# Re-partitioning the products by the bases with transfers inside SBUF instead of a round trip through DRAM

## The chip, the cores and the metric

The kernel runs on one core of a Trainium2 chip. The metric is the device time in microseconds (us) of one execution; the figure for the kernel before is the median of three timed runs. A profile of one further execution gives the trace from which all rows below are read. The engines are named as in the profile: PE (matmul), PEld (its weight loads), DVE (vector), ACT (scalar), POOL (GpSimd) and SP, which here only issues transfers.

## What is computed

Four graph layers follow each other on 6,250 nodes of 256 features, each with a residual and a layer norm. The change touches the last one, a relational layer with 32 relations whose weights are mixtures of 8 bases:

```python
weight = jnp.einsum('rb,bio->rio', w_comp, bases)     # 32 x 256 x 256 out of 8 bases
xw = jnp.einsum('ni,rio->nro', h, weight)             # every node by every relation
msg = xw[src, rel_type] * norm
out = jax.ops.segment_sum(msg, dst, num_segments=h.shape[0])
return jax.nn.relu(out)
```

## The kernel before

The first three layers, the edge sort and the last gather are not touched. `relation_table` makes `xw` for all nodes as a table in DRAM (`rel_table`, 32 rows of 256 floats for each node), and `aggregate` then gathers rows of it, one for each edge.

`relation_table` goes over 49 tiles of 128 nodes. For a tile i the work is this, with the line numbers of the profile:

- DVE and PE turn the tile and split it into a high and a low part (L1701, L1793 to L1797), and PE multiplies it by the 8 bases in four column groups of 512 (`multiply`, L1712, 6 matmuls each). ACT copies each group of 512 from PSUM into `by_base` (`take_bases`, L1762). `by_base` is 128 partitions (a node each) of 8 x 256 floats: 1 MiB.
- The mixing by `w_comp` needs another layout: for a block q of 16 nodes, partition p has to hold base p % 8 of node 16 q + p // 8. So SP stores `by_base` to DRAM (`store_by_bases`, L1664, `by_bases_d`) and, when that has landed, loads it back in pieces of 256 floats (`load_rows`, L1670) into `rows`, which has two buffers. A load brings 8 blocks, side by side in each partition.
- DVE and ACT split `rows` into a high and a low part in two halves (`split_half`, L1809 and L1811; `high_half`, L1766), and PE expands each block to the 32 relations (`expand`, L1734, 12 small matmuls for each of four pairs). DVE and ACT copy the results from five PSUM banks into one of three stages (`take`, L1693), and SP stores a stage of 1 MiB to `rel_table` (`store_pair`, L1659), four stages for each tile.

A tile thus makes six transfers of 1 MiB, all of them on SP's queue. The order on the queue is written out: in turn i come the stores of the pairs 0, 1 and 2 of tile i-2, the store of tile i's `by_base`, the store of pair 3, then the load of tile i's rows. What waits for what around the change:

- ACT's first `take_bases` of a tile waits until the store of the tile before has landed (`rows_stored`), since `by_base` has one buffer.
- SP's load waits for the same store, and holds up every store behind it on SP.
- DVE's first `split_half` of a tile, one turn later, waits for the load (`rows_in`); the copies behind it on DVE wait too.
- A stage is filled again only when its store has landed (`stored[k]`).

Of the kernel before, what the change touches and what calls it, by code (L numbers as in the profile page):

```python
# [8 lines left out]
F32 = mybir.dt.float32  # L9
# [8 lines left out]
P = 128  # L18
NODES, D, EDGES = 6250, 256, 100000
RELS, BASES = 32, 8  # L20
EPS = 1e-5
TILES = -(-NODES // P)
# [68 lines left out]
def build(nc, x, src, dst, edge_type_32, edge_weight1, L0_gnn_W0, L0_gnn_b0, L0_gnn_g0, L0_gnn_beta0,  # L91
# [4 lines left out]
    with ctx:  # L96
        def sb(name, shape, dt=F32, where=ctx):
            return where.enter_context(nc.sbuf_tensor(name, shape, dt))

        def dram(name, shape, dt=F32):  # L100
            return nc.dram_tensor(name, shape, dt, kind="Internal").ap()
# [2 lines left out]
        table = [dram(f"table{i}", [TILES * P, D]) for i in range(3)]  # L104

        rel_table = dram("rel_table", [TILES * P, RELS * D])
        by_bases_d = dram("by_bases_d", [TILES * P, BASES * D])


        count_t = dram("count_t", [NT * P, STRIDE], F16)  # L110
# [1493 lines left out]
        def relation_table(own):  # L1604


            sem = lambda n: nc.alloc_semaphore(f"{n}_rel")
            (bases_in, comp_in, comp_zero, comp_split, bases_masked, bases_split, turned, halves_masked, halved, by_bases, bases_taken,
             rows_stored, rows_in, rows_masked, rows_high, rows_low, expanded, taken_dve, taken_act) = (
                sem(n) for n in ("bases_in", "comp_in", "comp_zero", "comp_split", "bases_masked", "bases_split", "turned", "halves_masked",  # L1610
                                 "halved", "by_bases", "bases_taken", "rows_stored", "rows_in", "rows_masked", "rows_high", "rows_low",
                                 "expanded", "taken_dve", "taken_act"))
            S = 3
            stored = [sem(f"stored{k}") for k in range(S)]
            BW = BASES * D
            LAG_E = 2
            SLOTS = 5
            raw = sb("bases_raw", [P, 2, BW], F32, own)
            b_hi, b_lo = sb("b_hi", [P, 2, BW], F32R, own), sb("b_lo", [P, 2, BW], F32R, own)
            comp = sb("comp", [P, 2, P], F32, own)  # L1620
            c_hi, c_lo = sb("c_hi", [P, P], F32R, own), sb("c_lo", [P, P], F32R, own)
            t_masked = sb("t_masked", [P, D], F32, own)
            t_hi, t_lo = sb("t_hi", [P, 2, D], F32R, own), sb("t_lo", [P, 2, D], F32R, own)
            by_base = sb("by_base", [P, BW], F32, own)
            rows = sb("rows", [P, 2, BW], F32, own)
            rows_m = sb("rows_m", [P, BW // 2], F32, own)
            r_hi, r_lo = sb("r_hi", [P, 2, BW // 2], F32R, own), sb("r_lo", [P, 2, BW // 2], F32R, own)
            stage = raw[:, :, :].rearrange("p k n -> p (k n)").rearrange("p (s n) -> p s n", s=2)
# [3 lines left out]
            base_bank = lambda n: psum[:, 1 + n % 2, :]  # L1632
# [5 lines left out]
            with nc.Block() as block:  # L1638
                @block.gpsimd
                def _(pool):  # L1640
                    nc.gpsimd.memset(comp[:, 0, :], 0.0).then_inc(comp_zero, 1)
                    pool.wait_ge(comp_zero, 1)
                    with nc.allow_non_contiguous_dma(reason="tables of 1 KB, once"):
                        for n in range(16):
                            pool.dma_start(comp[n * BASES:(n + 1) * BASES, 0, n % 4 * RELS:(n % 4 + 1) * RELS],
                                           L3_gnn_w_comp.rearrange("r b -> b r")).then_inc(comp_in, 16)
                    pool.wait_ge(comp_in, 16 * 16)

                @block.sync
                def _(sp):  # L1650
                    for k in range(2):
                        sp.dma_start(raw[:, k, :].rearrange("p (b o) -> p b o", o=D),
                                     L3_gnn_bases[:, k * P:(k + 1) * P, :].rearrange("b i o -> i b o")).then_inc(bases_in, 16)

                    def store_pair(i, pair):
                        n = i * 4 + pair
                        sp.wait_ge(taken_dve, 2 * (n + 1))
                        sp.wait_ge(taken_act, 2 * (n + 1))
                        sp.dma_start(rel_table.rearrange("(i p) n -> i p n", p=P)[i, :, pair * 2048:(pair + 1) * 2048], stages[n % S])\  # L1659
                            .then_inc(stored[n % S], 16)  # L1660

                    def store_by_bases(i):
                        sp.wait_ge(bases_taken, 4 * (i + 1))
                        sp.dma_start(by_bases_d[i * P:(i + 1) * P, :], by_base[:, :]).then_inc(rows_stored, 16)  # L1664

                    def load_rows(i):
                        sp.wait_ge(rows_stored, 16 * (i + 1))
                        if i >= 2:
                            sp.wait_ge(rows_low, 2 * (i - 1))
                        sp.dma_start(rows[:, i % 2, :].rearrange("p (q c) -> p q c", c=D),  # L1670
                                     by_bases_d[i * P:(i + 1) * P, :].rearrange("n w -> (n w)")
                                     .rearrange("(q p c) -> p q c", p=P, c=D)).then_inc(rows_in, 16)

                    for i in range(TILES + LAG_E):
                        for pair in range(4):
                            if i >= LAG_E:
                                store_pair(i - LAG_E, pair)
                            if pair == 2 and i < TILES:
                                store_by_bases(i)
                        if i < TILES:  # L1680
                            load_rows(i)
                    for k in range(S):
                        sp.wait_ge(stored[k], 16 * ((TILES * 4 + S - 1 - k) // S))

# [66 lines left out]
                @block.scalar  # L1751
                def _(act):
                    for k in range(2):
                        act.wait_ge(bases_masked, k + 1)
                        nc.scalar.copy(b_hi[:, k, :], rows[:, k, :]).then_inc(bases_split, 1)

                    def take_bases(i, c):
                        n = i * 4 + c
                        if c == 0 and i > 0:
                            act.wait_ge(rows_stored, 16 * i)  # L1760
                        act.wait_ge(by_bases, n + 1)
                        nc.scalar.copy(by_base[:, c * 512:(c + 1) * 512], base_bank(n)).then_inc(bases_taken, 1)  # L1762

                    def high_half(i, h):
                        act.wait_ge(rows_masked, 2 * i + h + 1)
                        nc.scalar.copy(r_hi[:, h, :], rows_m[:, :]).then_inc(rows_high, 1)  # L1766

                    for i in range(TILES + LAG_E):
                        for c in range(4):
                            if i < TILES:  # L1770
                                take_bases(i, c)
                            if i >= LAG_E:
                                for g in (1, 3):
                                    take(act, nc.scalar.copy, taken_act, i - LAG_E, c, g)
                            if c % 2 == 1 and 0 <= i - 1 < TILES:
                                high_half(i - 1, c // 2)

                @block.vector
                def _(dve):
# [19 lines left out]
                    def split_half(i, h):  # L1799
                        here = rows[:, i % 2, h * (BW // 2):(h + 1) * (BW // 2)]  # L1800
                        if h == 0:
                            dve.wait_ge(rows_in, 16 * (i + 1))

                        if 2 * i + h > 0:
                            dve.wait_ge(rows_high, 2 * i + h)
                            dve.wait_ge(rows_low, 2 * i + h)
                        if i > 0:
                            dve.wait_ge(expanded, out_no(i - 1, 2 * h + 1, 3) + 1)
                        nc.vector.tensor_scalar(rows_m[:, :].bitcast(I32), here.bitcast(I32), MASK, None, ALU.bitwise_and).then_inc(rows_masked, 1)  # L1809
                        dve.wait_ge(rows_masked, 2 * i + h + 1)  # L1810
                        nc.vector.tensor_tensor(r_lo[:, h, :], here, rows_m[:, :], ALU.subtract).then_inc(rows_low, 1)  # L1811
# [146 lines left out]
        with tables:  # L1958
            relation_table(tables)
# [30 lines left out]
```

## Time and profile before

| what | us |
|---|---|
| median of the three runs | 5566.4 (5561.46 to 5567.1) |
| the profiled execution, its time | 5557.16 |
| its span in the trace | 5555.4 |
| `relation_table`, from the first copy into `by_base` to the first gather of `aggregate` | about 874 (3548 to 4422) |
| `aggregate`, gather by gather | about 1105 (4422 to 5527) |

The page gives shares of the whole span, which averages over stages with different limits. The stage that the change touches is read by itself: busy times, granted clock and DMA share of a stretch of it, the waits in that stretch, and the transfers in it. The stretch from 3600 to 4350 us holds no start and no end of the stage; 43 loads of `rows` were issued in it.

### The profile page before, as it was taken

The page shows a single profiled execution, that of the slowest core. Times are in us where ns is not written, and L with a number is a line of the kernel's source. Part 1 is how long each engine was busy: PE and PEld are TensorE (multiplying, and loading weights), DVE is VectorE, ACT ScalarE, POOL GpSimd, SP SyncE. Part 2 cuts the span into 40 slices and gives each one's busy share as a digit, 9 for nine tenths or more (in the row PEclk, how much of TensorE's full clock was granted, in tenths as well). Part 3 has the DMA queues.
Part 4 walks back from the last instruction along what each step waited for, and adds up shares of the span by engine and source line. Part 5 has one row for each costly group of instructions (what it writes and reads, how often), then busy time and mean ns, then how long its engine had stood idle before and what let it go on. Part 6 is the DMA issues. An engine that isn't in the chain of part 4 may idle for free. (4 is left out here: it accounts for less than half of the span.)

```text
span 5555.4 us, 60943 instructions
## 1 busy us (share of the span) xinstructions
PE 4007.1 (72%) x17200; PEld 2957.6 (53%) x17200; DVE 2199.8 (40%) x5193; ACT 2479.3 (45%) x5161; POOL 1637.9 (29%) x1722
## 2 busy tenths in 40 slices
PE   0117976888799978999979999466767555656553
PEld 0105654665588866777758888344444334444342
DVE  8831111111433343434343111455555544444446
ACT  0024543555566655555547666244444322222221
POOL 1077777772000000000000000100000177777773
PEclk9999988999899999999989999688888677676776
DMA  9522332332645549999956444499999733333333
GB/s 394 231 82 76 111 99 67 110 99 77 204 150 156 154 120 231 226 222 223 222 148 182 144 144 133 149 366 360 372 350 370 302 104 103 102 103 103 103 102 97
DMA packets 851477, 985.04 MB, mean 177 GB/s; under 512 B 390425, under 2 KB 783809, under 8 KB 813202
## 3 DMA queue, kind: packets, MB, share of 16 engines
q1 hardware_dynamic: 692668, 760.04, 43.6%
q0 software_dynamic: 68640, 118.18, 7.7%
q10 hardware_dynamic: 89907, 103.65, 5.9%
q8 instruction: 126, 2.06, 0.2%
q14 instruction: 136, 1.11, 0.1%
HBM read 455.94 MB, written 446.94 MB: 163 GB/s over the span
## 5 line engine op out<-in xcount | busy, mean ns | idle before, releaser
L1858 POOL DMA_INDIRECT work<-rel_table,idx_rel x832 | 808.8, 972 | 1143.5 <-PEq L1864 890.4
L1872 PE MATMUL psum<-work,onehot 128*128 128x256 f32 x1664 | 625.9, 542 | 449.8 <-DMA work<-rel_table,idx_rel 307.4
L191 POOL DMA_INDIRECT count_t<-count_col,at_t x783 | 764.4, 976 | 248.1 <-issue 248.1
L1872 PEld LDWEIGHTS psum<-work,onehot 128*128 128x128 f32 x1664 | 433.6, 273 | 642.1 <-DVE work L1897 514.1
L1200 PE MATMUL psum<-hl_gcn,values_gcn 128*128 128x512 f32 x2450 | 638.6, 410 | 73.7 <-ACT values_gcn L1114 55.2
L788 PE MATMUL psum<-hl_first,values_first 128*128 128x512 f32 x2450 | 681.8, 401 | 0.0
L1848 ACT ACTIVATE onehot<-onehot,weight 128x128 f32<-128x128 f32 x832 | 265.5, 389 | 800.3 <-DVE onehot L1885 800.3
L1200 PE MATMUL psum<-hl_sage,values_sage 128*128 128x512 f32 x2450 | 589.3, 398 | 36.7 <-ACT values_sage L1114 23.9
L1200 PE MATMUL psum<-hl_mean,values_mean 128*128 128x512 f32 x2450 | 561.2, 391 | 24.7 <-ACT values_mean L1114 23.2
L1897 DVE TENSOR_TENSOR work<-work,psum 128x256 f32 x832 | 350.6, 421 | 567.1 <-PE psum L1872 472.5
L1200 PEld LDWEIGHTS psum<-hl_gcn,values_gcn 128*128 128x128 f32 x2450 | 454.9, 191 | 211.8 <-ACT values_gcn L1114 71.0
L788 PEld LDWEIGHTS psum<-hl_first,values_first 128*128 128x128 f32 x2450 | 470.7, 194 | 164.6 <-issue 22.3
L738 ACT ACTIVATE values_first<-state 128x512 fp32r<-128x512 f16 (+2 forms) x650 | 390.3, 602 | 346.7 <-DMA state<-count_t 201.6
L1200 PEld LDWEIGHTS psum<-hl_sage,values_sage 128*128 128x128 f32 x2450 | 459.7, 190 | 138.0 <-ACT values_sage L1114 39.2
L1200 PEld LDWEIGHTS psum<-hl_mean,values_mean 128*128 128x128 f32 x2450 | 460.3, 189 | 126.0 <-ACT values_mean L1114 26.2
L795 PE MATMUL psum<-values_first,ones_r 128*1 128x512 f32 (+2 forms) x650 | 263.3, 412 | 284.7 <-ACT values_first L738 284.7
L1114 ACT CAST values_mean<-chunk_mean 128x640 fp32r<-128x640 f16 (+1 forms) x500 | 355.2, 718 | 163.3 <-PE psum L1200 157.9
L1114 ACT CAST values_sage<-chunk_sage 128x640 fp32r<-128x640 f16 (+1 forms) x500 | 344.9, 716 | 134.8 <-PE psum L1200 110.4
L1114 ACT CAST values_gcn<-chunk_gcn 128x640 fp32r<-128x640 f16 (+1 forms) x500 | 338.2, 717 | 123.1 <-DMA chunk_gcn<-count_t 92.9
L1734 PE MATMUL psum<-r_hi,c_hi 32*128 32x512 f32 x784 | 118.2, 589 | 262.7 <-ACT bases_raw L1693 157.4
L1734 PEld LDWEIGHTS psum<-r_hi,c_hi 32*128 32x128 f32 x784 | 47.5, 217 | 351.7 <-ACT bases_raw L1693 192.1
L1089 POOL DMA_DIRECT2D table<-sparse_gcn x49 | 26.5, 542 | 697.6 <-DVE sparse_gcn L1322 697.6
(296 smaller groups left out, 4716.5 us busy)
## 6 DMA issues: line engine op xcount, KB each, us to landing
rel_table<-bases_raw SPq DMA_DIRECT2D x131, 1024.0 KB
count_t<-state SPq DMA_DIRECT2D x50, 1568.0 KB, 27.6
chunk_sage<-count_t SPq DMA_DIRECT2D x225, 320.0 KB, 3.2
count_c<-chunk_gcn ACTq DMA_DIRECT2D x225, 320.0 KB, 3.4
chunk_mean<-count_c SPq DMA_DIRECT2D x225, 320.0 KB, 3.1
state<-count_t SPq DMA_DIRECT2D x275, 256.0 KB, 3.2
rel_table<-stage SPq DMA_DIRECT2D x65, 1024.0 KB, 7.0
by_bases_d<-by_base SPq DMA_DIRECT2D x49, 1024.0 KB, 6.6
```

Source lines behind the costliest of these rows:

```text
L191: pool.indirect_dma_start(count_t_flat, bass.IndirectOffsetOnAxis(at_t[:, col:col + 1], 0), count_col[:, col:col + 1], None).then_inc(scat ...
L738: nc.scalar.activation(values[:, s % V_RING, 0:w], chunk[:, m % R, b % CH_B, 0:w], ACT.Copy, accum_out=part_d[:, b, g:g + 1]).then_inc(con ...
L788: return nc.tensor.matmul(accs(k), values[:, (g * KT + b) % V_RING, k * P:(k + 1) * P], hl[:, b, :], start=b == 0, stop=b == KT - 1)
L795: return nc.tensor.matmul(deg_bank[0:1, 0:tiles[g] * P], ones_r[:, 0:1], values[:, (g * KT + b) % V_RING, 0:tiles[g] * P], start=b == 0, s ...
L1089: pool.dma_start(target[n * P:(n + 1) * P, :], sparse[:, n % 2, :]).then_inc(sparse_out[n % 2], 16)
L1114: nc.scalar.copy(values[:, s % V_RING, 0:w], chunk[:, m % C_RING, b % CH_B, 0:w]).then_inc(converted, 1)
L1200: return nc.tensor.matmul(accs(k), values[:, (g * KT + b) % V_RING, k * P:(k + 1) * P], hl[:, b, :], start=b == 0, stop=b == KT - 1)
L1734: ins = nc.tensor.matmul(out_bank(n), c[here, :], r[here, h, pair % 2 * 512:(pair % 2 + 1) * 512], start=m == 0, stop=m == 2)
L1848: ins = nc.scalar.activation(hot, hot, ACT.Copy, scale=weight[:, ds(it * (OH_RING * GROUP) + (g * GROUP + k), 1)])
L1858: pool.indirect_dma_start(gathered[:, q % RING * GROUP + k, :], None, rows_dram, bass.IndirectOffsetOnAxis(idx_rel[:, pair:pair + 1], 0))\
L1872: ins = nc.tensor.matmul(products[:, slot, :], onehot[:, slot, :], gathered[:, g * GROUP + k, :], start=True, stop=True)
L1897: nc.vector.tensor_tensor(tile, tile, products[:, g * GROUP + k, :], ALU.add).then_inc(added_sums, 1)
```

## The change

The DRAM buffer `by_bases_d` goes, and with it the store and the load. `by_base` gets a second buffer, used in turn. In their place SP issues eight transfers from SBUF to SBUF for each tile (`move_rows`): the block q reads 16 partitions of `by_base`, 8 KiB of each, and writes 128 partitions of `rows`, 1 KiB of each. They stand where the store of `by_base` stood, behind the store of pair 2, and wait for the four copies into `by_base` and, from tile 2 on, until the buffer of `rows` that they write has been split. ACT's first copy of a tile now waits for the moves of two tiles earlier. `rows_in` becomes two semaphores, one for each buffer; a tile's eight moves raise one by 128. 16 partitions of `by_base` are named in each source pattern, in place of 128.

```diff
-            by_base = sb("by_base", [P, BW], F32, own)
+            by_base = sb("by_base", [P, 2, BW], F32, own)
...
-                    def store_by_bases(i):
+                    def move_rows(i):
+
                         sp.wait_ge(bases_taken, 4 * (i + 1))
-                        sp.dma_start(by_bases_d[i * P:(i + 1) * P, :], by_base[:, :]).then_inc(rows_stored, 16)
-
-                    def load_rows(i):
-                        sp.wait_ge(rows_stored, 16 * (i + 1))
                         if i >= 2:
                             sp.wait_ge(rows_low, 2 * (i - 1))
-                        sp.dma_start(rows[:, i % 2, :].rearrange("p (q c) -> p q c", c=D),
-                                     by_bases_d[i * P:(i + 1) * P, :].rearrange("n w -> (n w)")
-                                     .rearrange("(q p c) -> p q c", p=P, c=D)).then_inc(rows_in, 16)
+                        for q in range(P // 16):
+                            sp.dma_start(rows[:, i % 2, q * D:(q + 1) * D],
+                                         by_base[q * 16:(q + 1) * 16, i % 2, :].rearrange("n (b c) -> n b c", c=D)).then_inc(rows_in[i % 2], 16)
...
                             if pair == 2 and i < TILES:
-                                store_by_bases(i)
-                        if i < TILES:
-                            load_rows(i)
+                                move_rows(i)
...
-                        if c == 0 and i > 0:
-                            act.wait_ge(rows_stored, 16 * i)
+                        if c == 0 and i >= 2:
+                            act.wait_ge(rows_in[i % 2], all_in * (i // 2))
                         act.wait_ge(by_bases, n + 1)
-                        nc.scalar.copy(by_base[:, c * 512:(c + 1) * 512], base_bank(n)).then_inc(bases_taken, 1)
+                        nc.scalar.copy(by_base[:, i % 2, c * 512:(c + 1) * 512], base_bank(n)).then_inc(bases_taken, 1)
...
                         if h == 0:
-                            dve.wait_ge(rows_in, 16 * (i + 1))
+                            dve.wait_ge(rows_in[i % 2], all_in * (i // 2 + 1))
```

On SP's queue a turn in the middle of the stage reads so before (the stages are named `bases_raw` or `stage` by the memory that they lie in):

```order
L1664 DMA by_bases_d<-by_base 128x2048
L1659 DMA rel_table<-bases_raw 128x2048
L1670 DMA rows<-by_bases_d 128x8x256
L1659 DMA rel_table<-stage 128x2048
L1659 DMA rel_table<-bases_raw 128x2048 x2
L1664 DMA by_bases_d<-by_base 128x2048
```

The same turn with the change, where the stores have moved to L1661 and the moves are L1670:

```order
L1670 DMA rows<-by_base 128x1x256 x8
L1661 DMA rel_table<-bases_raw 128x2048 x2
L1661 DMA rel_table<-stage 128x2048
L1661 DMA rel_table<-bases_raw 128x2048
L1670 DMA rows<-by_base 128x1x256 x8
```

The four stores of a turn keep their order; the eight moves take the place of the store of `by_base`, and the load behind the next store is gone.

## Rows read from the trace of the kernel before

**Rows 1.** Busy times by stretch: us, each engine's busy (count), PEclk, DMA share, GB/s.
```profile
3548.00:4422.00 874.00, 598.85 (x3618) 376.00 (x3616) 474.27 (x729) 404.49 (x686) 0.00 (x0) 0.85 0.93 354
3600.00:4350.00 750.00, 527.53 (x3194) 330.84 (x3197) 420.21 (x649) 356.44 (x605) 0.00 (x0) 0.86 0.95 363
```

**Rows 2.** DMA view, 3600 to 4350: packets, queue, then issues, KB each, median us to landing.
```profile
DMA packets 75893, 272.37 MB, mean 363 GB/s; under 512 B 4145, under 2 KB 48177, under 8 KB 48177
q1 hardware_dynamic: 75845, 271.76, 94.7%
...
rel_table<-stage SPq DMA_DIRECT2D x58, 1024.0 KB, 7.1
rows<-by_bases_d SPq DMA_DIRECT2D x43, 1024.0 KB, 6.6
by_bases_d<-by_base SPq DMA_DIRECT2D x43, 1024.0 KB, 6.7
```

**Rows 3.** Waits, 3600 to 4350: who waited for whom, us, times, longest; then SP's queue.
```profile
PEld psum L1734 <- ACT bases_raw L1693: 167.2, 57, 5.9
PE psum L1734 <- ACT bases_raw L1693: 144.3, 57, 5.5
ACT by_base L1762 <- DMA by_bases_d<-by_base: 134.7, 43, 4.7
DVE rows_m L1809 <- DMA rows<-by_bases_d: 125.7, 43, 5.8
...
PE psum L1734 <- ACT stage L1693: 78.2, 29, 5.3
...
SPq L1658 <- ACT bases_raw L1693: 293.1, 115, 7.8
SPq L1670 <- DMA by_bases_d<-by_base: 186.4, 43, 6.0
SPq L1658 <- ACT stage L1693: 147.4, 58, 8.6
```

**Rows 4.** Four short stretches, columns as in rows 1: load, stores, stores alone, two stores.
```profile
3919.60:3924.00 4.40, 4.40 (x30) 2.62 (x29) 1.29 (x2) 1.53 (x3) 0.00 (x0) 0.65 0.92 315
3908.00:3919.00 11.00, 6.33 (x43) 3.89 (x41) 7.65 (x12) 6.07 (x11) 0.00 (x0) 1.00 0.98 402
59.00:67.00 8.00, 0.00 (x0) 0.00 (x0) 7.79 (x13) 0.00 (x0) 0.00 (x0) 1.00 1.00 423
33.00:48.00 15.00, 0.00 (x0) 0.00 (x0) 14.62 (x28) 0.00 (x0) 0.00 (x0) 1.00 1.00 379
```

**Rows 5.** DMA view of two of these: 3919.6 to 3924 (first), 33 to 48 (rest).
```profile
DMA packets 1034, 1.39 MB, mean 315 GB/s; under 512 B 17, under 2 KB 986, under 8 KB 986
...
DMA packets 551, 5.69 MB, mean 379 GB/s; under 512 B 99, under 2 KB 99, under 8 KB 99
q1 hardware_dynamic: 416, 4.64, 83.5%
q10 hardware_dynamic: 134, 1.04, 16.4%
```

**Rows 6.** The line views of L345 and of SP's load: duration ns, start us.
```profile
L345 ACTq DMA_DIRECT2D rec_d<-prep_space x1: 531/531/531, 28.0 to 28.0; - x1
...
L1670 SPq DMA_DIRECT2D rows<-by_bases_d x43: 370/371/371, 3606.6 to 4336.7; - x43
```

**Rows 7.** Timeline of SP over a turn: start us, us, what.
```profile
3910.97 0.35 SPq L1664 DMA_DIRECT2D by_bases_d<-by_base  x1
3912.87 0.32 SPq L1659 DMA_DIRECT2D rel_table<-bases_raw  x1
3918.00 0.37 SPq L1670 DMA_DIRECT2D rows<-by_bases_d  x1
3919.64 0.32 SPq L1659 DMA_DIRECT2D rel_table<-stage  x1
```

More of the change, by code:

```diff
@@ L106, in build @@
         rel_table = dram("rel_table", [TILES * P, RELS * D])
-        by_bases_d = dram("by_bases_d", [TILES * P, BASES * D])
         count_t = dram("count_t", [NT * P, STRIDE], F16)
@@ L1608, in relation_table @@
             (bases_in, comp_in, comp_zero, comp_split, bases_masked, bases_split, turned, halves_masked, halved, by_bases, bases_taken,
-             rows_stored, rows_in, rows_masked, rows_high, rows_low, expanded, taken_dve, taken_act) = (
+             rows_masked, rows_high, rows_low, expanded, taken_dve, taken_act) = (
                 sem(n) for n in ("bases_in", "comp_in", "comp_zero", "comp_split", "bases_masked", "bases_split", "turned", "halves_masked",
-                                 "halved", "by_bases", "bases_taken", "rows_stored", "rows_in", "rows_masked", "rows_high", "rows_low",
+                                 "halved", "by_bases", "bases_taken", "rows_masked", "rows_high", "rows_low",
                                  "expanded", "taken_dve", "taken_act"))
@@ L1614, in relation_table @@
             stored = [sem(f"stored{k}") for k in range(S)]
+            rows_in = [sem(f"rows_in{k}") for k in range(2)]
+            all_in = 16 * (P // 16)
             BW = BASES * D
```

## Prediction

> **What bounds the kernel now.** I read the stretch 3600 to 4350 us of `relation_table` alone, first its busy times, then its transfers, then its waits. In the busy times no engine is near the stretch's 750 us: PE has 527.5 us at a granted clock of 0.86, DVE 420, ACT 356; but the 16 DMA engines are busy for 0.95 of it and move 363 GB/s [rows 1]. The transfers show why: 43 loads of `rows` were issued, so a tile takes 750 / 43 = 17.4 us, and 271.76 MB / 43 is six transfers of 1.05 MB for each [rows 2]. The waits fit: SP waits for ACT and DVE to fill a stage (293 + 147 us), ACT and DVE wait for transfers, PE waits for ACT (144 + 78 us) [rows 3]. These waits go round in a ring of three stages, whose slowest member is the landing of stores: 7.1 us in the median [rows 2], where one transfer by itself needs 2.6 (below). So stores queue behind other transfers, and what counts is the time that the DMA engines need for a tile: 0.95 x 17.4 = 16.5 us, plus 0.9 us in which they stand idle.
>
> **What the change removes.** Two of the six transfers. In a stretch that holds stores only, 402 GB/s at a share of 0.98 are 410 GB/s for busy engines [rows 4], so a store of 1.049 MB takes 2.56 us, five take 12.8, and the load has the other 16.5 - 12.8 = 3.7 us. A stretch that is nearly all load (986 of 1034 packets are under 2 KB) gives 315 / 0.92 = 342 GB/s with some store in it, or some 3.2 us for a load [rows 4, 5]. Removed are thus 2.56 + 3.7 = 6.3 us a tile. Two waits go with them: ACT's for the store of `by_base`, 134.7 us or 3.1 us a tile, and SP's before the load, 186 us, behind which stores stood ready [rows 3, 7]. Neither is worth anything by itself while the DMA engines are the bound: a store that is issued earlier waits in the queue instead. I credit them with 0.2 of the 0.9 us of idle.
>
> **What it adds.** Eight moves of 131 KB a tile. Issuing costs SP about 8 x 0.35 = 2.8 us by the rows of its other transfers [rows 6, 7], in place of 0.72; with four stores at 0.32, SP has 4.1 us of work in 17.4, and the store of pair 3, which stands behind the moves, was going to queue anyway (its landing takes 7.1 us where 2.56 would do). If the queue were empty there, this would cost 2 us a tile. DVE's wait for `rows` stays. Before, the data were there two landings after the copies (6.7 and 6.6 us [rows 2]); the moves have the same 13 us for a queue of some 5 us and themselves, so they cost DVE nothing until they take over 8 us. `by_base` doubled costs no time.
>
> That leaves the time M that the moves take from the DMA engines, and no row has a transfer from SBUF to SBUF. The nearest one is the load: it too comes in pieces of 1 KB into the same `rows`, at 3.2 to 3.7 us. But a load or store here touches all 128 partitions of SBUF at once, and a move reads only 16. In proportion to the partitions, an eighth of the rate, eight moves would take 8 x 2.48 = 19.8 us (2.48 is 1.049 MB at the 423 GB/s of stores alone [rows 4]). So M lies between 3.2 and 19.8 us. One place in the trace says something between. From 33 to 48 us a store that was issued at 28.0 on ACT's queue (`rec_d`, 125 partitions, 12,800 bytes of each) runs beside the clearing stores of `count_t`, which read 128 partitions evenly [rows 5, 6]. The engines' share is 1.00 there as in the stretch with clearing stores alone, and yet they move 379 GB/s, not 423 [rows 4]: in 15 us 0.66 MB less, for the 1.04 MB of that odd store [rows 5]. I read this as readers that meet in one part of SBUF and share its rate (the table's DRAM side could be at fault too, which these rows don't exclude). A byte that is read so costs 0.63 byte more: for 1.049 MB, 0.63 x 2.48 = 1.56 us for each other reader met. On 3.45 us that gives M = 5.0 with one other reader, 6.6 with two, 8.1 with three. The 16 engines that run a move read 16 neighbouring partitions, which is more crowding than in the odd store, but they don't march quite in step, as stores end at different times on them. I take the middle of two and three: M = 7.35.
>
> Here the Trainium skill speaks against the change. SBUF — State Buffer, Door 1, says that SBUF's partitions hang on 16 ports for transfers and that partitions 0 to 15 reach only four of them, measured at 104 GB/s for 1 MiB. By that, M would be 1.049 / 0.104 = 10.1 us, an estimate from that page, and the sum 10.24 + 10.1 + 0.9 = 21.2 us a tile, +186 us. The odd store of 33 to 48 us agrees that uneven reading costs; no row here shows a transfer confined to 16 partitions.
>
> **The sum.** Four stores 10.24 + moves 7.35 + idle 0.7 = 18.3 us a tile against 17.4: +0.9, for 49 tiles +43 us. On the profiled execution's span that is 5598 us. That execution took 5557.2, 9 us under the median of the runs, so against the median I predict 5566.4 + 43 = 5609 us. Break-even is M = 6.5.
>
> **The rivals.**
>
> Free moves, faster. If SBUF serves 16 partitions as fast as 128, M is 3.2 to 3.7 and the DMA engines need 13.4 to 13.9 us a tile. Next in line is PE: without its waits for ACT it has (750 - 144 - 78) / 43 = 12.3 us a tile [rows 1, 3], so DMA stays first, closely, and the doubled `by_base` now pays. With 0 to 0.9 us of idle a tile takes 13.4 to 14.8 us, a gain of 2.6 to 4.0, or 127 to 196 us: about 5409 us. For it: the load's pieces are as small, and the rows of 33 to 48 us may be DRAM's doing. Against it: those same rows. The skill has a sentence on this side as well: DMA: Bandwidth & Descriptors, Why small descriptors are slow, says that transfers within SBUF don't suffer from small pieces; that concerns the pieces and not the ports, and the load's rate shows little suffering even with DRAM at one end.
>
> In step, slower still. If a move's 16 partitions are a quarter of what SBUF can serve and the engines do march in step, M is 4 x 2.48 = 9.9 us, more than break-even by 3.4: DMA needs 20.1 us a tile, DVE's split comes late too, and with 0.9 of idle the tile takes 21.0: +3.6, +176 us, 5742. It decides from M = 8.6 on (+105 us). For it: stores that start on an empty queue start together on all engines. Against: a queue that is never empty (share 0.95) lets engines drift. The page on SBUF of the Trainium skill, by its estimate above, comes out here.
>
> Engines out of step, a little faster. With one or two readers met, M is 5.0 to 6.5, and the tile gets 0 to 1.5 us shorter: 0 to 75 us, about 5530. Within 11 us of no change lies M from 6.3 to 6.7.
>
> That the change doesn't do what it says: SP's rows show that store and load are gone and eight moves stand there, so I give this nothing.
>
> **How the numbers follow.** The forecast's case, M from 6.6 to 8.6: 40%, with its own range 5571 to 5671. In step, M above 8.6: 18%, 3 of them beyond 10.5. Out of step, M from 5.0 to 6.6: 16%. Free moves: 26%. The range 5410 to 5720 leaves out the upper half of the case in step (10%) and the better half of the free moves (10%). A measurement of this kernel can tell about 0.2%, or 11 us, from no change. Within that are 6 of the forecast's case and 6 of the case out of step: 12%. Faster: 26 + 10 = 36%. Slower: 34 + 18 = 52%.
>
> **What would show it.** In a stretch in the middle of the stage, right is: 5.24 MB a tile instead of 6.3, a DMA share still at 0.95 or over, and a rate of 5.24 MB / 18.3 us, about 287 GB/s. Free moves show as 355 GB/s or more at tiles of 13.4 to 14.8 us. In step shows as 250 GB/s. ACT's wait before L1762 should be gone in every case (L1759 with the change), and SP should show eight issues of 0.3 to 0.4 us; if one took 1 us or more, SP would be the bound and my sum wrong. If the DMA share falls well below 0.95 while tiles get longer, the ring of waits and not the moves' reading is the cause: the eight moves would land too late for DVE, which shows as DVE's wait for `rows` growing beyond its 125.7 us. Stretches outside `relation_table` should keep their times: `aggregate` about 1105 us.

## The result, and the profile after

The change makes the kernel faster: 5498.1 us in the median of four runs (5485.4 to 5508.1) against 5563.9 (5561.1 to 5567.1), a ratio of 0.9881 (95% interval 0.9865 to 0.9897), or 66 us. I had forecast 5609, 43 us slower. The time lies inside the stated range of 5410 to 5720 us, but the change went the other way than forecast.

The stage has shortened, and little else. From the first copy into `by_base` to the first gather of `aggregate` it took 873 us (3548.7 to 4422.1), and takes 810:

```profile
L1759 ACT COPY by_base<-psum x196: 575/587/610, 3545.1 to 4317.9; 128x512 f32<-128x512 f32 x196
...
L1855 POOL DMA_INDIRECT work<-rel_table,idx_rel x832: 942/946/1460, 4355.2 to 5411.3; - x167
```

(The tile view of `by_base` and the line view of the gather, with the change: duration ns, then first and last start in us.)

The middle of the stage, 3600 to 4280 us with the change (columns as in rows 1):

```profile
3600.00:4280.00 680.00, 511.71 (x3094) 322.72 (x3098) 412.63 (x630) 357.68 (x588) 0.00 (x0) 0.83 0.96 324
```

Against [rows 1] the DMA share is the same (0.96 for 0.95) and the rate is lower (324 GB/s for 363), while tiles are finished faster. So the DMA engines are still the bound, and the work that they need for a tile got smaller. How much smaller, the transfers of the same stretch tell:

```profile
DMA packets 72433, 220.44 MB, mean 324 GB/s; under 512 B 8038, under 2 KB 50913, under 8 KB 50913
q1 hardware_dynamic: 72386, 219.84, 96.0%
...
rel_table<-bases_raw SPq DMA_DIRECT2D x112, 1024.0 KB, 6.7
rel_table<-stage SPq DMA_DIRECT2D x56, 1024.0 KB
rows<-by_base SPq DMA_DIRECT2D x336, 128.0 KB
```

336 moves are 42 tiles in 680 us, 16.2 us a tile where it was 17.4 [rows 2]. 0.96 x 16.2 = 15.5 us of DMA work, of which four stores are 10.1: the moves take 5.4 us a tile, not the 7.35 of the forecast. Stores land 6.7 us after their issue in the median (7.1 before), and the waits answer those of [rows 3] (42 tiles in place of 43):

```profile
PEld psum L1731 <- ACT bases_raw L1690: 136.7, 56, 5.5
PE psum L1731 <- DVE bases_raw L1690: 114.7, 35, 5.0
DVE rows_m L1806 <- DMA rows<-by_base: 109.7, 42, 3.9
...
SPq L1660 <- ACT bases_raw L1690: 107.9, 29, 5.2
SPq L1660 <- ACT stage L1690: 52.9, 14, 4.8
```

ACT's wait for the buffer is gone from the list, DVE's for `rows` is 2.6 us a tile (2.9 before), and SP waits 4.4 us a tile instead of 14.6, since a move now keeps it for 0.87 us in the median:

```profile
L1670 SPq DMA_DIRECT2D rows<-by_base x336: 588/867/2339, 3604.9 to 4278.1; - x168
```

(Line view with the change: issue time in ns, least, median, most.)

The records of single packets say more than a mean. A tile has 1,024 pieces of 1 KB, or 64 for each of the 16 DMA engines, in the load before as in the moves now. The time of a piece does not spread evenly but heaps up at 46, around 83 and around 150 ns. The next table counts them for this kernel and for the experiments below; it is worked out from the packet records of each trace between 3700 and 4200 us of the records' own clock, which starts some 10 us ahead of that of the views (the last three columns: moves or load, stores, and the whole tile).

```
pieces of 1 KB         mean   under  65 to  103 to  140 ns     moves  stores  tile
                       ns     65 ns  103    140     and over   us     us      us
before (the load)       57.9   93%     2%     1%     3%         3.71   12.70  17.44
the change              83.9   54%    17%     7%    21%         5.37   10.09  16.27
e1_own_partition        47.9   99%     0%     0%     0%         3.07   10.15  14.42
e9_eighth_alternating   61.5   65%    29%     6%     0%         3.94   10.15  14.76
e2_every_eighth         68.1   45%    50%     5%     0%         4.36   10.12  15.15
e10_order_04152637      84.6   52%    21%     7%    20%         5.41   10.07  16.35
e6_order_02134657      103.1   42%    13%     8%    37%         6.60   10.05  18.37
e5_same_block          150.1    6%     4%     3%    87%         9.61   10.13  21.05
e4_one_buffer           87.3   49%    19%     8%    24%         5.59   10.22  19.23
```

### The profile page after: what moved, and what is told of

Same layout as the page of the kernel before. It is cut to its first block and busy times, and to the rows that moved or that the text cites. A ratio compares the mean times of both kernels' runs of the same rounds, so it can differ in the third digit from the quotient of the medians.

```text
span 5483.6 us, 61236 instructions
## 1 busy us (share of the span) xinstructions
PE 3985.6 (73%) x17200; PEld 2940.3 (54%) x17200; DVE 2205.7 (40%) x5193; ACT 2489.6 (45%) x5161; POOL 1633.1 (30%) x1722
## 5 line engine op out<-in xcount | busy, mean ns | idle before, releaser
L1869 PE MATMUL psum<-work,onehot 128*128 128x256 f32 x1664 | 608.6, 530 | 462.0 <-DMA work<-rel_table,idx_rel 299.9
L1869 PEld LDWEIGHTS psum<-work,onehot 128*128 128x128 f32 x1664 | 418.5, 263 | 652.4 <-DVE work L1894 543.3
L794 PEld LDWEIGHTS psum<-values_first,ones_r 128*1 128x1 f32 x650 | 54.0, 83 | 316.0 <-ACT values_first L737 189.0
```

What stands on the lines that cost most here:

```text
L794: return nc.tensor.matmul(deg_bank[0:1, 0:tiles[g] * P], ones_r[:, 0:1], values[:, (g * KT + b) % V_RING, 0:tiles[g] * P], start=b == 0, s ...
L1869: ins = nc.tensor.matmul(products[:, slot, :], onehot[:, slot, :], gathered[:, g * GROUP + k, :], start=True, stop=True)
```

## The experiments

Theory A: readers that meet in one part of SBUF (the core's own memory, which `by_base` and `rows` lie in) share its rate, and the 16 engines of a move meet only as long as they are at the same move; an engine that has got ahead is at other partitions. Theory B: a piece from SBUF to SBUF has a price of its own, or SP's slow issuing sets the pace.

**No meetings.**

```diff
-                                         by_base[q * 16:(q + 1) * 16, i % 2, :].rearrange("n (b c) -> n b c", c=D))
+                                         by_base[:, i % 2, q * D:(q + 1) * D])
```

> The changed kernel, but each of the eight moves of a tile reads 1 KB of each of the 128 partitions of by_base and writes it to the same partition of rows: the same bytes, pieces and issues, no crossing of partitions (so the values that are mixed are not the ones that belong together). Theory A, readers that meet in one part of SBUF share its rate: no readers meet any more, a piece takes the 46 ns that a load's piece takes, the moves take 64 x 46 ns = 2.9 us of a tile instead of some 5.4, and a tile takes 13.5 to 14.8 us instead of 16.2: 5370 to 5430 us. Theory B, a piece that goes from SBUF to SBUF has a price of its own, or SP's issuing of some 0.9 us a move sets the pace: nothing changes, 5485 to 5510 us, and SP's issues stay at about 0.87 us.

Measured: 5406.1 us, 0.9732 (0.9716 to 0.9748) of the kernel before. 99% of the pieces stay under 65 ns, and the tile takes 14.4 us. A piece from SBUF to SBUF costs no more than one of the load, and theory B falls. SP's issues stay long here (0.81 us in the median), so it isn't the meetings alone that make them long, and they are not the bound.

```profile
3700.00:4200.00 500.00, 390.33 (x2557) 246.16 (x2556) 338.31 (x521) 290.31 (x487) 0.00 (x0) 0.91 0.93 365
...
L1670 SPq DMA_DIRECT2D rows<-by_base x279: 470/808/2085, 3703.0 to 4199.9; - x140
```

(Stretch 3700 to 4200 of this kernel, then its moves on SP.) The rate is that of the kernel before, 365 GB/s, with a sixth less to carry for each tile: this is what the rival of free moves would have looked like, 92 us below the change.

**Meetings throughout.**

```diff
-                                         by_base[q * 16:(q + 1) * 16, i % 2, :].rearrange(...)
+                                         by_base[0:16, i % 2, :].rearrange(...)
```

> The changed kernel, but all eight moves of a tile read the same 16 partitions, block 0 (so seven eighths of the rows hold the wrong nodes). Theory A: an engine that gets ahead of another no longer comes to other partitions with its next move, so the readers meet throughout. With four to a part of SBUF a piece takes about 150 ns, the moves 9.8 us of a tile, and the tile 20.5 us: about +210 us, 5700 us. Theory B: nothing changes, 5485 to 5510 us.

Measured: 5749.8 us, 1.0350 (1.0329 to 1.0371). 87% of the pieces take 140 ns or more, the moves 9.6 us. That is the rival "in step" of the prediction (9.9 us, 5742 us), made to happen.

```profile
3700.00:4200.00 500.00, 290.71 (x1738) 183.34 (x1738) 227.23 (x348) 197.24 (x325) 0.00 (x0) 0.76 0.93 243
```

The share is 0.93 as without meetings, at 243 GB/s in place of 365, and the two kernels differ only in the places that the moves read and write: part of what counts as busy is waiting. SP's issues lengthen with it, to 1.38 us in the median (1.19 in e6 below):

```profile
L1670 SPq DMA_DIRECT2D rows<-by_base x189: 600/1384/3663, 3698.0 to 4197.5; - x189
```

**Another order of the same moves, and its control.**

```diff
-                        for q in range(P // 16):
+                        for q in (0, 2, 1, 3, 4, 6, 5, 7):      # e6
+                        for q in (0, 4, 1, 5, 2, 6, 3, 7):      # e10
```

> The changed kernel with the eight moves of a tile issued in the order of blocks 0, 2, 1, 3, 4, 6, 5, 7. If partitions 32 apart hang on the same part of SBUF, two moves in a row now read the same parts, so an engine has to be two moves ahead to get out of another's way. Theory A: more meetings, the moves take 6.5 to 7.5 us instead of 5.4: 5550 to 5600 us. Theory B, or parts of SBUF that are laid out in another way: no change, 5485 to 5510 us.

> The changed kernel, blocks of 16 neighbours, in the order 0, 4, 1, 5, 2, 6, 3, 7: another order in which two moves in a row read different parts of SBUF, as the order of the change has it. It is the control to e6. Theory A: as the change, 5480 to 5515 us. If any order other than the one of the change costs what e6's did: 5550 to 5600 us.

Measured: 5581.9 us for e6, 1.0046 (1.0028 to 1.0065) of the kernel before, and 5506.2 us for e10, 0.9910 (0.9893 to 0.9926). Same bytes, same sources and targets; only the order differs, and e6 gives back the whole gain, while e10 stays with the change.

```profile
3700.00:4200.00 500.00, 342.64 (x2040) 216.44 (x2041) 272.49 (x417) 235.95 (x390) 0.00 (x0) 0.80 0.93 291
...
3700.00:4200.00 500.00, 368.04 (x2245) 231.81 (x2243) 298.16 (x455) 258.41 (x426) 0.00 (x0) 0.84 0.95 321
```

(The same stretch, e6, then e10.) In e6 four of a tile's eight moves follow a move whose partitions lie 32 below (0 to 15, then 32 to 47). That this hurts says two things: partitions 32 apart share a part of SBUF, and what saves the change is that the next move reads elsewhere. The Trainium skill has that layout (SBUF — State Buffer, Door 1: a step of 32 stays on the same port), and the runs agree with it.

**Fewer that can meet.** Block q takes the nodes q, q+8, ... instead of 16 neighbours, and the gather's places in the table follow.

```diff
-                                         by_base[q * 16:(q + 1) * 16, i % 2, :].rearrange("n (b c) -> n b c", c=D))
+                                         by_base[q:P:8, i % 2, :].rearrange("n (b c) -> n b c", c=D))
...
-o(nc.vector.tensor_scalar(place_low[:, :], idx_rel[:, :], 7, 31, ALU.logical_shift_right, ALU.bitwise_and))
-o(nc.vector.tensor_scalar(place_mid[:, :], idx_rel[:, :], 127, 5, ALU.bitwise_and, ALU.logical_shift_left))
+o(nc.vector.tensor_scalar(place_low[:, :], idx_rel[:, :], 10, 3, ALU.logical_shift_right, ALU.bitwise_and))
+o(nc.vector.tensor_scalar(place_mid[:, :], idx_rel[:, :], 3, 28, ALU.logical_shift_right, ALU.bitwise_and))
...
```

> The changed kernel with other blocks: block q holds the nodes q, q+8, ..., q+120 of the tile instead of 16 neighbours, so a move reads every eighth partition; the places in the table that the gather looks up follow (four more DVE instructions of about 1 us, once). The sum is the reference's. Theory A: 16 partitions spread over all 128 lie on twice as many parts of SBUF, at most two readers meet, a piece takes 46 ns alone and some 84 with one other, the moves take 3.3 to 4.2 us of a tile instead of 5.4, the tile 14.2 to 15.2 us: 5410 to 5455 us. Were it only the number of partitions of a move that counts, and not where they lie, nothing would change: 5485 to 5510 us.

Measured: 5445.9 us, 0.9801 (0.9783 to 0.9818). Pieces of 140 ns and more are gone; half lie around 80. The moves take 4.4 us, a little over the 3.3 to 4.2 expected. Issued in the order 0, 4, 1, 5, 2, 6, 3, 7, so that the next move again reads elsewhere:

> Blocks of every eighth node as in e2, issued in the order 0, 4, 1, 5, 2, 6, 3, 7. In e2 the blocks 0 to 3 lie on the same parts of SBUF, if neighbours in fours share one, and 4 to 7 on the others, so an engine has to be four moves ahead of another to get out of its way; now one move is enough. Theory A: the moves take 3.4 to 4.0 us of a tile instead of e2's 4.3, the tile 14.5 to 14.9 instead of 15.15: 5415 to 5437 us. If the order of blocks doesn't count: as e2, 5440 to 5450 us.

Measured: 5427.9 us, 0.9771 (0.9755 to 0.9788): 70 us below the change, 22 above the kernel without any meeting.

```profile
3700.00:4200.00 500.00, 390.80 (x2445) 246.54 (x2444) 323.84 (x497) 279.43 (x462) 0.00 (x0) 0.87 0.97 347
...
3700.00:4200.00 500.00, 382.23 (x2502) 241.21 (x2502) 329.91 (x505) 283.01 (x473) 0.00 (x0) 0.91 0.96 356
```

(The same stretch, e2, then e9.) From 324 to 347 and 356 GB/s at one and the same share.

**The halves of the change apart.** The second buffer without the moves (in the kernel before), and the moves without the second buffer:

```diff
-                        if c == 0 and i > 0:                       # e3, from the kernel before
-                            act.wait_ge(rows_stored, 16 * i)
+                        if c == 0 and i >= 2:
+                            act.wait_ge(rows_stored, 16 * (i - 1))
...
-                        if c == 0 and i >= 2:                      # e4, from the change
-                            act.wait_ge(rows_in[i % 2], all_in * (i // 2))
+                        if c == 0 and i >= 1:
+                            act.wait_ge(rows_in[(i - 1) % 2], all_in * ((i - 1) // 2 + 1))
...
```

> The kernel before, with by_base doubled and ACT waiting for the store of two tiles earlier: the second half of the change alone. By the prediction's sum the DMA engines are the bound and ACT's wait of 3.1 us a tile is worth at most the 0.2 us of idle that was credited: 5554 to 5564 us. The rival, that a good part of the 66 us came from ACT's wait and not from the transfers: 5510 to 5540 us.

> The changed kernel with one by_base again: ACT's first copy of a tile waits for the moves of the tile before. The transfers are the same. If the DMA engines are the bound and the buffer is only cover: 5490 to 5520 us. If the second buffer carries the gain: back to 5540 us or more, with ACT's wait for the moves above 3 us a tile.

Measured: the buffer alone 5576.6 us, 1.0039 (1.0030 to 1.0049), a little slower; the moves alone 5641.9 us, 1.0154 (1.0137 to 1.0171), slower by 84 us. Of e3 I had expected no change, and got a small loss; for e4 I had named both outcomes, and the one in which the buffer carries the gain came. In e4 the transfers cost what they cost in the change (5.59 and 10.22 us), but the DMA engines are no longer kept busy:

```profile
3700.00:4200.00 500.00, 320.93 (x1922) 201.06 (x1920) 250.14 (x389) 218.12 (x362) 0.00 (x0) 0.78 0.83 272
...
ACT by_base L1759 <- DMA rows<-by_base: 175.4, 26, 7.6
...
SPq L1660 <- ACT bases_raw L1690: 160.6, 50, 4.2
```

(e4: the stretch, the longest wait in it, and SP's longest.) ACT waits 6.7 us a tile for its own products to leave, where in the kernel before it was 3.1, and the copies of stages stand behind that wait, so stores come late (SP's wait for them is 82.3 us in the same stretch of the change): a share of 0.83, or 3.3 us of idle a tile. So the buffer is worth 144 us once the moves are there and nothing before, where ACT's wait of 3.1 us left the DMA share at 0.95 [rows 1, 3]. In e3 ACT's wait went to DVE, whose wait for `rows` grew from 2.9 to 4.6 us a tile (134.8 us, 29 times):

```profile
DVE rows_m L1809 <- DMA rows<-by_bases_d: 134.8, 29, 6.5
```

Why e3 is not just equal but 0.4% slower is shown in part: by the packet records its load takes 3.87 us a tile in place of 3.71, some 8 of the 23 us. Why its pieces take longer, and where the rest goes, no run shows.

**Another queue for the moves.** GpSimd issues them in place of SP, with the blocks of the change (e7) and with those of e2 (e8):

```diff
-                            if pair == 2 and i < TILES:
-                                move_rows(i)
...
+                    for i in range(TILES):
+                        move_rows(i)          # in GpSimd's program, with the same waits
```

> The changed kernel with the moves issued by GpSimd, which is idle in this stage, instead of SP. SP's stores no longer stand behind eight issues of 0.87 us. If SP's issuing holds up the stores, the stage loses 0.3 to 0.7 us a tile: 5465 to 5485 us. If SP's long issues are only the full queue pushing back, as theory A has it, the transfers take what they take: 5485 to 5515 us. Two queues that take turns on an engine may also pull the engines apart or together; I can't say which way.

> Both: blocks of every eighth node, moves issued by GpSimd. If e2 gains and the queue is neutral, as e2: 5410 to 5455 us. If the queue gains too, 5390 to 5430 us.

Measured: 5709.5 us for e7, 1.0270 (1.0250 to 1.0290), and 5538.2 us for e8, 0.9965 (0.9949 to 0.9981): 211 and 92 us worse than the same moves on SP. Both expectations failed.

```profile
3700.00:4200.00 500.00, 295.79 (x1772) 187.14 (x1773) 233.48 (x360) 201.53 (x336) 109.17 (x192) 0.76 0.83 251
...
q1 hardware_dynamic: 13773, 100.28, 51.1%
q0 software_dynamic: 9121, 24.93, 31.8%
...
rows<-by_base POOLq DMA_DIRECT2D x192, 128.0 KB, 7.5
...
DVE rows_m L1809 <- DMA rows<-by_base: 188.0, 24, 9.8
```

(e7: the stretch, the two queues, the moves, DVE's wait.) The moves take 0.318 of 500 us for 24 tiles, 6.6 us a tile instead of 5.4, half of them land more than 7.5 us after their issue, and the engines idle for a sixth of the time. The packet records show that stores go between a tile's moves: from the first packet of the moves to the last 13.4 us pass, and store packets take 6.4 us of DMA work in that time (e8: 9.9 and 4.6). In the change, with all on one queue, it is 7.3 and 1.1 us (means of 30 tiles). So the last move ends 16.2 us after the first was issued instead of 11.5, and DVE waits 7.8 us a tile for it instead of 2.6. The queue isn't all that differs: GpSimd's moves are recorded as packets of 4 KB, not of 1 KB, and no run separates the two. SP is rid of the moves here and nothing is gained, so its long issues in the change were not the cost that they looked like.

## Why the prediction was wrong

**The bound was read rightly.** DMA work for a tile sets its time before and after (shares 0.95 and 0.96), the two removed transfers were worth the 6.3 us of the sum (12.70 + 3.71 becomes 10.09 of stores), and the idle that was left, 0.6 us a tile, is near the 0.7 assumed.

**The step that failed is the size of M.** It was put at 7.35 us, between two and three readers met, and is 5.37. 2.0 us for 49 tiles are 97 us: all but 12 of the 109 us between the forecast's +43 and the measured -66. The four stores, at 10.09 us for the 10.24 of the sum, make another 7, and in the profiled executions `aggregate` is 5 us shorter. Break-even was 6.5, so the error turned the sign. Three parts went into M, and each was off:

- The piece alone: 3.45 us was taken between 3.2 and 3.7 of the load; without meetings it is 3.07 (e1). The load's mean of 57.9 ns has a tail, 3% of its pieces at 140 ns and more, that the moves of e1 don't have.
- The price of one other reader: 1.56 us by the odd store of 33 to 48 us [rows 4, 5]. The heaps at 46, 83 and 150 ns, read as no, one and three others, are some 36 ns, or 2.3 us for 64 pieces, for each. The odd store's loss was a mean over packets of which few met anything: from 33 to 48 us, 303 of the 370 data packets of the clearing stores take under 500 ns, as all 270 do that run alone from 59 to 67 us, and only the other 67 take longer, up to 1186 ns. What those met no run shows.
- The number of readers met: 2.5 was taken. By that price it is (5.37 - 3.07) / 2.3 = 1.0; more than half of the pieces meet no one. Here the reasoning was weak: I named what lets engines drift apart and then weighed it by eye. With the right price and three readers met, M would have been 10.0; e5 shows 9.6 where drift can't help.

**The rivals.** "Engines out of step, a little faster", at 16% and about 5530 us, is what happened, by its mechanism and its size (M of 5.0 to 6.5 us): e5 shows what moves cost that can't get out of each other's way, and e6 against e10 that it helps an engine to be a move ahead only if the next move reads elsewhere. The packet records don't name the engine, so the drift itself is inferred. "In step" exists (e5, 5750 us for a forecast of 5742) but took moves that all read the same partitions. "Free moves" (5409 us) comes close to what SBUF without meetings gives (e1, 5406), with moves of 3.07 us where it had 3.2 to 3.7.

**The rule against the change.** The Trainium skill's 104 GB/s for partitions 0 to 15 (SBUF — State Buffer, Door 1) is near the mark for moves that stay there: e5's 1.049 MB in 9.61 us are 109 GB/s. It doesn't hold for a row of moves that go through all partitions in turn: 1.049 MB in 5.37 us are 195 GB/s.

**SP.** I reckoned eight issues of 0.35 us; they are 0.87 in the median and 1.05 in the mean, and the prediction said that 1 us or more would make SP the bound. It isn't: eight moves and four stores keep SP for 11.3 us of a tile's 16.2 (by the mean durations from 3700 to 4200 us), and it still waits 4.4 us a tile for ACT and DVE. In e1, with issues of 0.96 us in the mean, a tile takes 14.4 us.

**The second buffer.** I wrote that it costs nothing and, while DMA is the bound, brings next to nothing. Alone that is so (e3). With the moves it is worth 144 us (e4): I took the wait that it removes at the 3.1 us of the kernel before and didn't ask how long that wait would be with eight moves in place of one store.

## What to carry to other kernels

Here transfers between partitions of SBUF were worth it even at 16 partitions a time, since the parts of SBUF that they read change from one transfer to the next and the source has two buffers: choose source partitions that lie far apart (every eighth beat 16 neighbours by 52 us here), and an order in which no two neighbours in the queue read the same part (another 18 us; the wrong order cost 84). Where a transfer's price depends on how many others it meets, take the price from the least crowded and the most crowded case and don't pick the middle: a cheap variant that can't meet and one that always meets bracket it. And when a change has two halves, ask of each wait that a half removes how long it would be with the other half in place.

## What the runs showed of the hardware

- A piece of 1 KB takes 46 to 47 ns in the median on a DMA engine that meets no other, from DRAM (the load before) or from SBUF (e1). With all moves on the same 16 partitions it takes 150 ns in the mean (e5). The heaps at 46, 83 and 150 ns fit some 36 ns more for each other engine that reads in the same part of SBUF at the time.
- A full DMA share doesn't mean full transfers: 0.93 stood at 365 GB/s (e1) and at 243 GB/s (e5).
- Where SP issues the moves they keep it for 0.74 (e2) to 1.38 us (e5) in the median each, and in the change the stores between them for 0.66 and 0.70, against 0.32 to 0.37 for SP's transfers in [rows 6, 7]. The issues are long without meetings too (0.81 in e1). What SP waits for there no run shows.
- Moves that GpSimd issues are not kept together by the order on SP: 6.4 us of store packets ran between the first and the last packet of a tile's moves (e7), against 1.1 us with all on SP.
